# Splitting the refill of a buffer of expert shares into two halves, and storing the shares with two DMAs instead of one

## The chip, the cores and the metric

One Trainium2 chip with 8 cores. Every core runs the same program on its own four images, and no core talks to another. The metric is the device time in microseconds of the slowest core, the median over the runs shown.

## The reference

The input is x, 32 images of 64 channels by 56 by 56 pixels. First comes a pooled attention (queries from a 16 by 16 pooling, keys from four poolings, 8 heads), whose output is resized to 56 by 56 and added to x. Then each pixel is a token of 64 channels and goes through a mixture of 8 experts, of which the router picks two:

```python
logits = tokens.astype(jnp.float32) @ router_w.astype(jnp.float32).T
probs = jax.nn.softmax(logits, axis=-1)
rw, re = jax.lax.top_k(probs, TOP_K)
...
for e in range(E):
    h = jax.nn.gelu(tokens @ w1[e] + b1[e], approximate=False)
    y = h @ w2[e] + b2[e]
    out = out + combine[:, e:e + 1] * y
```

The kernel computes all 8 experts for every token and multiplies the hidden values of each expert by its share, which is zero for those not picked. Those shares are what the change is about.

## The kernel before

A core holds its four images as two pairs (PAIRS = 2); a pair fills the 128 partitions with 2 x 64 channels. A pair's 3136 pixels are cut into 7 chunks of 448, so the second stage has 14 chunks (ALL), numbered c = 0 to 13. The first stage (normalisation, pooling, attention) fills about the first 120 us; the second stage, one round per chunk, the rest.

A round of the second stage goes like this. The chunk is centred and given its logits (TensorE, L1195), the norm and the top two experts are found (VectorE L1359 to L1389, GpSimd L1433 to L1481, ScalarE), and the shares come out as a tile `share` with tokens on the partitions. TensorE transposes it (L1206, "rows"), and ScalarE copies 16 rows of the result, 2 images by 8 experts, into `exact` (L1291, in the step "shares"). The hidden layer lies with its 64 hidden channels of two experts on the 128 partitions, so each row of shares has to stand on 64 partitions. This is done through memory: `store_shares` writes the 16 rows of 448 floats into a scratch tensor in DRAM (L1557), and `spread_shares` reads them back with eight DMAs of 224 KB, each of which copies two rows onto 64 partitions (L1573). The target is one of two buffers of 8 units, `weights[0]` (in the tile `early`) for even chunks and `weights[1]` (in the tile `prob`) for odd ones. A unit u = 2e + b is expert pair e of image b; the even expert of the pair stands on partitions 0 to 63, the odd one on 64 to 127. Both halves of a buffer, units 0 to 3 and 4 to 7, have a semaphore of their own.

For each unit TensorE does the first layer in two matmuls (L1248), ScalarE the Gelu in place in PSUM (L1326), VectorE multiplies by the share (`weigh`, L1419), and TensorE does the second layer (L1270). `first` of unit u waits until VectorE has done unit u - 4 of the same chunk's count (four PSUM banks). `weigh` of units 0 and 4 waits for the semaphore of its half. At the end of a chunk VectorE adds the result to x (L1427), and the sync engine writes it out (L1588).

The order of the work on each engine is written out by hand: lists ORDER_PE, ORDER_ACT, ORDER_DVE, ORDER_POOL and ORDER_SP for the start, then BODY_PE and so on, repeated with the chunk number raised by one. The engines go through their lists in order, and a wait holds up all that stands behind it. The sync engine's body is `("spread", 3), ("store", 4), ("out", 1)`: the spread of a chunk, the store of the next, the output of a chunk that is done. In BODY_PE the step `("rows", 3)` stands behind `("first", 2, 4)`, in BODY_ACT `("shares", 3)` behind `("gelu", 2, 3)`. In ORDER_PE each "rows" of c stands behind ("first", c-1, 4) or ("first", c-1, 5).

The semaphores in play are `exact_ready` (one for each chunk whose rows are in `exact`), `stored` (16 for each DMA of a store), `weights_ready[slot][half]` (16 for each spread DMA) and `hidc_ready` (one for each unit that VectorE has multiplied, so 8 a chunk). ScalarE waits for `stored` before it writes `exact` again, two chunks later.

Of the kernel before, what the change touches and what calls it, by code (L numbers as in the profile page):

```python
# [22 lines left out]
F32 = mybir.dt.float32  # L23
# [11 lines left out]
CHUNK = PIX // CHUNKS  # L35
# [23 lines left out]
EXPERTS = 8  # L59
EPAIRS = EXPERTS // 2  # L60
UNITS = 2 * EPAIRS
# [32 lines left out]
def pool_spans():  # L94
# [146 lines left out]
    ("onorm", 1, 1),  # L241
]
ORDER_SP = [
    ("store", 0), ("spread", 0), ("sums_out", 1), ("sums_in", 1), ("store", 1), ("parts_out", 1), ("spread", 1),
    ("parts_in", 1), ("out", 0), ("store", 2), ("spread", 2), ("out", 1), ("store", 3), ("spread", 3), ("out", 2),
    ("store", 4), ("spread", 4), ("store", 5),
]
BODY_PE = [
    ("first", 2, 3), ("open", 2), ("first", 2, 4), ("rows", 3), ("first", 2, 5), ("second", 2, 0), ("first", 2, 6),
# [15 lines left out]
    ("low", 1), ("gap", 1), ("expert_shares", 1), ("scale", 2),  # L265
]
BODY_SP = [
    ("spread", 3), ("store", 4), ("out", 1),
]


# [59 lines left out]
def build(nc, t, out):  # L331
# [1 line left out]
    x_dram = t["x"].rearrange("(p b) c h w -> p (b c) (h w)", b=2)  # L333
    out_dram = out.rearrange("(p b) c h w -> p (b c) (h w)", b=2)

    rows_dram = nc.dram_tensor("rows", [2, 2 * EXPERTS, CHUNK], F32).ap()
    sums_dram = nc.dram_tensor("sums_rows", [4, 4 * NQ], F32).ap()
    parts_dram = nc.dram_tensor("parts_rows", [4, 4 * NQ], F32).ap()

    with ExitStack() as ctx:  # L340
        def sb(name, shape, dtype=F32):
            return ctx.enter_context(nc.sbuf_tensor(name, shape, dtype))

        def sem(name):
            return ctx.enter_context(nc.semaphore(name))
# [70 lines left out]
        exact = sb("exact", [128, 2, CHUNK])  # L416
# [4 lines left out]
        weights = (early[:, 0:UNITS * CHUNK].rearrange("p (u n) -> p u n", u=UNITS),  # L421
                   prob[:, 1, :, :, :, :].rearrange("p u a g q -> p (u a g q)")[:, 0:UNITS * CHUNK]
                   .rearrange("p (u n) -> p u n", u=UNITS))
# [41 lines left out]
        z_ready, hid_ready, hidc_ready, w2_done, y_ready, exact_ready = (  # L465
            sem(n) for n in ("z_ready", "hid_ready", "hidc_ready", "w2_done", "y_ready", "exact_ready"))
        stored = sem("stored")
        sums_out, sums_in, sums_inverted, parts_out, parts_in = (
            sem(n) for n in ("sums_out", "sums_in", "sums_inverted", "parts_out", "parts_in"))
        weights_ready = [[sem(f"weights_ready{slot}_{half}") for half in range(2)] for slot in range(2)]  # L470
# [8 lines left out]
        def after(engine, semaphore, count):  # L479
            if count > 0:  # L480
                engine.wait_ge(semaphore, count)
# [6 lines left out]
        def bank(b, parts, n, first=0):  # L488
            return ps[0:parts, b, first:first + n]

        def flat(a):
            n = len(a.shape)
            if n == 2:
                return a[:, :]
            return a[:, :, :].rearrange("p a b -> p (a b)") if n == 3 else \
                a[:, :, :, :].rearrange("p a b c -> p (a b c)")
# [684 lines left out]
        def chunk_at(c):  # L1181
            return c // CHUNKS, slice(c % CHUNKS * CHUNK, (c % CHUNKS + 1) * CHUNK)
# [103 lines left out]
        def shares_out(c):  # L1286
            act = nc.scalar
            after(act, shtr_ready, c + 1)
            rows = slice(64, 64 + 2 * EXPERTS)
            after(act, stored, 16 * (c - 1))  # L1290
            act.activation(exact[rows, c % 2, :], ps[rows, P_FC, 0:CHUNK], ACT.Copy).then_inc(exact_ready, 1)  # L1291
            act.activation(shares[:, c % RING, :], bank(P_FC, 128, CHUNK), ACT.Copy).then_inc(shares_ready, 1)

# [194 lines left out]
        def repeated(steps):  # L1488
            return [(s[0], c + s[1], *s[2:]) for c in range(ENTRY, ALL + 3) for s in steps if c + s[1] < ALL]
# [32 lines left out]
        @block.sync  # L1522
        def _(sp):
            def load(p, k):
                at = slice(k * CHUNK, (k + 1) * CHUNK)
                sp.dma_start(xp[:, p, at], x_dram[p, :, at]).then_inc(x_in[p][k], 16)

            def load_consts(consts, arrived):
                for dst, name in consts:
                    sp.dma_start(flat(dst), t[name]).then_inc(arrived, 16)  # L1530


            load(0, 0)
            sp.dma_start(center[:, 0:128], t["k_center"]).then_inc(center_in, 16)
            load(0, 1)
            sp.dma_start(misc[:, :], t["k_misc"]).then_inc(misc_in, 16)
            for k in range(2, CHUNKS):
                load(0, k)
            sp.dma_start(poolm[:, :], t["k_pool"]).then_inc(pool_in, 16)
            load_consts(conv_consts, conv_in)  # L1540
            for k in range(CHUNKS):
                load(1, k)
            load_consts(attn_consts, attn_in)
            for dst, name in ((raw_wq, "wq"), (raw_wk, "wk")):
                sp.dma_start(dst, t[name]).then_inc(attn_in, 16)
            for dst, name in raw_consts:
                sp.dma_start(dst, t[name]).then_inc(raw_in, 16)
            sp.dma_start(raw_resize, t["k_resize"]).then_inc(resize_in, 16)
            load_consts(expert_consts, expert_in)


            def store_shares(c):
                slot = c % 2
                sp.wait_ge(exact_ready, c + 1)
                for half in range(2):
                    after(sp, weights_ready[slot][half], 64 * (c // 2))
                sp.dma_start(rows_dram[slot], exact[64:64 + 2 * EXPERTS, slot, :]).then_inc(stored, 16)  # L1557


            def spread_shares(c):  # L1560
                slot = c % 2
                after(sp, hidc_ready, UNITS * (c - 1))
                if c == 0:
                    sp.wait_ge(proj_ready, PAIRS)
                    sp.wait_ge(vp_ready, PAIRS)
                if c == 1:
                    sp.wait_ge(pv_ready, 4 * PAIRS)
                sp.wait_ge(stored, 16 * (c + 1))
                for half in range(2):
                    for b in range(2):  # L1570
                        for odd in range(2):
                            first = EXPERTS * b + 4 * half + odd
                            sp.dma_start(weights[slot][64 * odd:64 * odd + 64, 4 * half + b:4 * half + b + 3:2, :],  # L1573
                                         rows_dram[slot, first:first + 3:2, :].partition_broadcast(64)
                                         ).then_inc(weights_ready[slot][half], 16)


            def run_sp(steps):
                for s in steps:
                    if s[0] == "store":  # L1580
                        store_shares(s[1])
                    elif s[0] == "spread":
                        spread_shares(s[1])
                    elif s[0] == "out":

                        p, at = chunk_at(s[1])
                        sp.wait_ge(y_ready, s[1] + 1)
                        sp.dma_start(out_dram[p, :, at], xp[:, p, at]).then_inc(out_done[s[1] % CHUNKS], 16)  # L1588
                    elif s[0] == "sums_out":

                        sp.wait_ge(osum_ready, 2 * PAIRS)
                        sp.dma_start(sums_dram, osum[HD:HD + 97:32, :, :].rearrange("p b n -> p (b n)")
                                     ).then_inc(sums_out, 16)
                    elif s[0] == "sums_in":

                        sp.wait_ge(sums_out, 16)
                        sp.dma_start(sums[:, 0, :], sums_dram.rearrange("j (r n) -> (j r) n", r=32)
                                     ).then_inc(sums_in, 16)
                    elif s[0] == "parts_out":

                        sp.wait_ge(sums_inverted, 1)
                        sp.dma_start(parts_dram.rearrange("j (r n) -> (j r) n", r=32), sums[:, 1, :]
                                     ).then_inc(parts_out, 16)
                    elif s[0] == "parts_in":

                        sp.wait_ge(parts_out, 16)
                        sp.wait_ge(dlog_ready, 2)
                        for j in range(4):
                            sp.dma_start(den[32 * j:32 * j + 32, :, :].rearrange("p b n -> p (b n)"),
                                         parts_dram[j, :].partition_broadcast(32)).then_inc(parts_in, 16)  # L1610

            run_sp(ORDER_SP + repeated(BODY_SP))
            for k in range(CHUNKS):

                sp.wait_ge(out_done[k], PAIRS * 16)
# [57 lines left out]
```

## Time and profile before

| | us |
|---|---|
| median of 3 runs | 309.0 (308.45 to 310.47) |
| the profiled execution | 309.36 |
| its span on the slowest core (core 6) | 307.4 |
| spans of the other cores | 294.9 to 303.3 |
| busy: TensorE matmul, VectorE, ScalarE, GpSimd | 258.9, 195.8, 172.0, 112.9 |

The span goes from the first to the last instruction of the core. Lines such as L1573 are lines of the kernel. PE is TensorE (PEld its weight load), DVE VectorE, ACT ScalarE, POOL GpSimd, SP the sync engine and SPq its queue, whose rows are the issues of DMAs. Tile names are those of the program: the spread into `weights[0]` appears as early<-rows, that into `weights[1]` as prob<-rows, and a `weigh` as prob<-ps,early or prob<-ps,prob.

### The profile page before, as it was taken

Reading aid. Unit: us, or ns where it says so; the run is one execution under the profiler, and the core shown is the slowest. Engines: PE = TensorE matmul, PEld = TensorE weight load, DVE = VectorE, ACT = ScalarE, POOL = GpSimd, SP = SyncE. Lnnn points to the kernel's source line nnn. Section 1 sums busy time; section 2 is a strip of 40 time slices with the busy share of each in tenths; the row PEclk is TensorE's granted clock in tenths of the full one; section 3 lists DMA queues with packets and bytes.
Section 4 is the critical chain, followed back from the end, with each engine's and each line's share of the span. In section 5 each row is a group of like instructions: output and inputs, shape, how many; then the busy total and the mean of one; then the engine's idle time right before and its main releaser. Section 6 shows DMA issues by size and latency. Waiting matters only on the chain.

```text
span 307.4 us, 4751 instructions; the slowest of 8 cores (294.9 to 307.4 us)
## 1 busy us (share of the span) xinstructions
PE 258.9 (84%) x1380; PEld 170.8 (56%) x1380; DVE 195.8 (64%) x478; ACT 172.0 (56%) x388; POOL 112.9 (37%) x228
## 2 busy tenths in 40 slices
PE   4698679679989987688889699879989989997955
PEld 4598659453648644454455456546556555554522
DVE  0624966893555574274669597576866957976533
ACT  1615964654830366746546476745857757767521
POOL 5006660670030044424353445433444454454000
PEclk9959679655975578979799999979999999999978
DMA  6998000000000000828785957749569677778690
GB/s 153 255 343 286 3 1 2 1 0 0 2 0 2 0 2 6 183 65 162 182 144 145 211 135 158 163 115 229 152 166 197 168 167 200 177 187 187 150 237 30
DMA packets 24129, 38.16 MB, mean 124 GB/s; under 512 B 3924, under 2 KB 23220, under 8 KB 23864
## 3 DMA queue, kind: packets, MB, share of 16 engines
q1 hardware_dynamic: 24104, 37.86, 51.6%
q8 instruction: 12, 0.20, 0.3%
q14 instruction: 13, 0.11, 0.2%
HBM read 34.20 MB, written 3.65 MB: 123 GB/s over the span
## 4 chain that ended last, share of the span: by engine, by line
PE 26%; issue 18%; POOL 16%; DMA 16%; ACT 9%; DVE 8%; SPq 5%; POOLq 0%; DVEq 0%
DMA prob<-rows 6%; POOL rstd L1436 5%; PE ps L598 4%; DMA early<-rows 4%; POOL uts L1443 4%; DMA poolm<-in_k_pool 4%; SPq L1573 4%; PE ps L1248 3%; DMA rows<-exact 3%; PE ps L1270 3%; PE ps L573 2%; DVE negmax L1081 2%; PE ps L527 2%; PE ps L700 2%; ACT uts L1299 2%
## 5 line engine op out<-in xcount | busy, mean ns | idle before, releaser
L1326 ACT ACTIVATE ps<-ps,b 128x448 f32<-128x448 f32 x112 | 64.7, 605 | 23.2 <-PE ps L1248 22.3
L1248 PE MATMUL ps<-us,w1h 128*128 128x448 f32 x112 | 50.3, 449 | 18.4 <-DVE prob L1419 17.9
L1270 PE MATMUL ps<-prob,w 128*64 128x448 f32 x224 | 55.3, 590 | 3.1 <-DVE prob L1419 3.1
L1248 PEld LDWEIGHTS ps<-us,w1h 128*128 128x128 f32 x112 | 22.2, 198 | 50.2 <-issue 47.5
L1419 DVE TENSOR_TENSOR prob<-ps,prob 128x448 f32<-128x448 f32 x56 | 33.2, 616 | 24.6 <-DMA prob<-rows 19.7
L1419 DVE TENSOR_TENSOR prob<-ps,early 128x448 f32<-128x448 f32 x56 | 32.9, 617 | 18.0 <-issue 8.4
L1248 PE MATMUL ps<-us,w1l 128*128 128x448 f32 x112 | 42.8, 383 | 0.0
L1443 POOL TENSOR_TENSOR uts<-sq,uts 112x512 fp32r<-112x512 f32 x14 | 18.0, 1286 | 23.0 <-ACT uts L1299 23.0
L889 ACT ACTIVATE prob<-ps 119x512 f32<-119x512 f32 (+1 forms) x32 | 17.6, 596 | 15.1 <-PE ps L534 15.0
L1270 PEld LDWEIGHTS ps<-prob,w 128*64 128x64 f32 x224 | 14.0, 140 | 20.8 <-issue 11.5
L573 PE MATMUL ps<-center,xp 128*112 128x128 f32 x112 | 21.5, 369 | 4.6 <-DMA center<-in_k_center 3.6
L573 PEld LDWEIGHTS ps<-center,xp 128*112 128x112 f32 x112 | 20.3, 262 | 6.2 <-DMA center<-in_k_center 3.6
L1436 POOL TENSOR_TENSOR rstd<-varr,misc 112x8 f32<-112x8 f32 x14 | 23.1, 1652 | 1.1
L1081 DVE TENSOR_REDUCE negmax<-ps 128x2 f32<-128x474 f32 x32 | 19.6, 643 | 5.7 <-PE ps L527 5.5
L1248 PEld LDWEIGHTS ps<-us,w1l 128*128 128x128 f32 x112 | 22.7, 202 | 0.5
L598 PE MATMUL ps<-poolm,xn 112*128 112x88 f32 (+3 forms) x112 | 17.1, 314 | 5.9 <-DVE xn L1033 3.2
L527 PE MATMUL ps<-qk 32*128 32x238 f32 x64 | 16.8, 415 | 5.0 <-DVE negmax L1081 4.9
L1433 POOL TENSOR_TENSOR varr<-ssq,misc 112x8 f32<-112x8 f32 x14 | 2.9, 206 | 48.6 <-DVE ssq L1387 48.6
L1195 PEld LDWEIGHTS ps<-center,xp 128*112 128x112 f32 x112 | 15.7, 192 | 8.8 <-DVE xp L1345 5.8
L598 PEld LDWEIGHTS ps<-poolm,xn 112*128 112x128 f32 x112 | 16.4, 229 | 6.5 <-DVE xn L1033 3.4
L1319 ACT ACTIVATE us<-ps 128x448 fp32r<-128x448 f32 x28 | 14.9, 543 | 7.8 <-PE ps L1233 7.7
L1195 PE MATMUL ps<-center,xp 128*112 128x144 f32 x112 | 18.8, 315 | 0.1
(134 smaller groups left out, 455.6 us busy)
## 6 DMA issues: line engine op xcount, KB each, us to landing
early<-rows SPq DMA_DIRECT2D x56, 224.0 KB, 5.8
prob<-rows SPq DMA_DIRECT2D x56, 224.0 KB, 5.7
xp<-in_x SPq DMA_DIRECT2D x14, 224.0 KB, 8.5
out_x<-xp SPq DMA_DIRECT2D x14, 224.0 KB, 2.1
prob<-in_k_resize SPq DMA_DIRECT2D x1, 1792.0 KB, 12.7
poolm<-in_k_pool SPq DMA_DIRECT2D x1, 1015.0 KB, 11.0
den<-parts_rows SPq DMA_DIRECT2D x4, 128.0 KB, 7.7
rows<-exact SPq DMA_DIRECT2D x14, 28.0 KB, 1.5
```

Source lines behind the costliest of these rows:

```text
L527: return nc.tensor.matmul(bank(score_bank(p, b, n), 128, NKE, 256 * g), qk[r, p, b, g, 128 * qt:128 * qt + 128], qk[r, p, b, g, NQ:NTE], s ...
L573: i = pe.matmul(bank(P_TOK[n % DEEP], TILE, 128, 128 * j), xp[:, p, at:at + TILE], center[:, 0:128], start=True, stop=True)
L598: i = pe.matmul(place.rearrange("p (a r) -> p a r", a=2)[:, :, 0:length], xn[:, (CHUNKS * p + k) % DEEP, 128 * j:128 * j + 128], poolm[:, ...
L889: act.activation(prob[0:n, b, u, a, :, :].rearrange("p g q -> p (g q)"), bank(exp_bank(p, b, m), n, 2 * NQ), ACT.Exp, scale=SCALE).then_in ...
L1081: dve.tensor_reduce(negmax[:, b, qt, row:row + 2], src, AX_X, ALU.max, negate=True).then_inc(max_ready, 1)
L1195: i = pe.matmul(bank((P_FA, P_FB)[j // 2], TILE, 144, 144 * (j % 2)), xp[:, p, at:at + TILE], center[:, :], start=True, stop=True)
L1248: i = pe.matmul(bank(P_Z[u % 4], 128, CHUNK), w[:, 128 * e:128 * e + 128], us[:, c % RING, b, :], start=(w is w1h), stop=(w is w1l))
L1270: pe.matmul(ps[C * b:C * b + C, P_Y, 0:CHUNK], w2[:, e, :], hidc[:, u % HIDC, :], start=False, stop=(e == EPAIRS - 1), skip_group_check=Tr ...
L1326: act.activation(z, z, ACT.Gelu, bias=b1[:, u // 2:u // 2 + 1]).then_inc(hid_ready, 1)
L1419: dve.tensor_tensor(hidc[:, u % HIDC, :], bank(P_Z[u % 4], 128, CHUNK), weights[c % 2][:, u, :], ALU.mult).then_inc(hidc_ready, 1)
L1436: pool.tensor_tensor(rstd2[:, :], varr[:, :], misc[0:TILE, M_NEGHALF:M_NEGHALF + G], ALU.pow).then_inc(rstd2_ready, 1)
L1443: pool.tensor_tensor(uts[:, :, :, C:2 * C].rearrange("p j b c -> p (j b) c"), ut[:, :, :, :].rearrange("p j b c -> p (j b) c"), uts[:, :, ...
```

## The change

The wait for the buffer is made for each half: half h of chunk c waits until 4h + 4 units of chunk c - 2 have been multiplied, where before the whole spread waited for all eight. The spread becomes two steps in the sync engine's lists, always next to each other. The scratch tensor is laid out as [slot][odd][unit][448] instead of [slot][row][448], so that the store becomes two DMAs of 8 rows, one for each image, and the count of `stored` is 32 a chunk. Inside a half the loops over `odd` and b change places, so the partition halves are filled in the order lower, lower, upper, upper instead of lower, upper, lower, upper.

```diff
 ORDER_SP = [
-    ("store", 0), ("spread", 0), ("sums_out", 1), ("sums_in", 1), ("store", 1), ("parts_out", 1), ("spread", 1),
...
+    ("store", 0), ("spread", 0, 0), ("spread", 0, 1), ("sums_out", 1), ("sums_in", 1), ("store", 1), ("parts_out", 1),
...
 BODY_SP = [
-    ("spread", 3), ("store", 4), ("out", 1),
+    ("spread", 3, 0), ("spread", 3, 1), ("store", 4), ("out", 1),
 ]
...
-    rows_dram = nc.dram_tensor("rows", [2, 2 * EXPERTS, CHUNK], F32).ap()
+    rows_dram = nc.dram_tensor("rows", [2, 2, UNITS * CHUNK], F32).ap()
...
-            after(act, stored, 16 * (c - 1))
+            after(act, stored, 32 * (c - 1))
...
             def store_shares(c):
...
-                sp.dma_start(rows_dram[slot], exact[64:64 + 2 * EXPERTS, slot, :]).then_inc(stored, 16)
-
-
-            def spread_shares(c):
+                for b in range(2):
+                    first = 64 + EXPERTS * b
+                    sp.dma_start(rows_dram[slot].rearrange("o (e b n) -> e o b n", b=2, n=CHUNK)[:, :, b, :],
+                                 exact[first:first + EXPERTS, slot, :]).then_inc(stored, 16)
+
+
+            def spread_shares(c, half):
                 slot = c % 2
-                after(sp, hidc_ready, UNITS * (c - 1))
+                after(sp, hidc_ready, UNITS * (c - 2) + 4 * half + 4)
...
-                sp.wait_ge(stored, 16 * (c + 1))
-                for half in range(2):
+                sp.wait_ge(stored, 32 * (c + 1))
+                for odd in range(2):
                     for b in range(2):
-                        for odd in range(2):
-                            first = EXPERTS * b + 4 * half + odd
-                            sp.dma_start(weights[slot][64 * odd:64 * odd + 64, 4 * half + b:4 * half + b + 3:2, :],
-                                         rows_dram[slot, first:first + 3:2, :].partition_broadcast(64)
-                                         ).then_inc(weights_ready[slot][half], 16)
+                        units = rows_dram[slot, odd, :].rearrange("(u n) -> u n", n=CHUNK)
+                        sp.dma_start(weights[slot][64 * odd:64 * odd + 64, 4 * half + b:4 * half + b + 3:2, :],
+                                     units[4 * half + b:4 * half + b + 3:2, :].partition_broadcast(64)
+                                     ).then_inc(weights_ready[slot][half], 16)
```

## Rows read from the trace of the kernel before

**Rows 1.** The page's part 4, the chain that ended last, by engine

```profile
PE 26%; issue 18%; POOL 16%; DMA 16%; ACT 9%; DVE 8%; SPq 5%; POOLq 0%; DVEq 0%
```

**Rows 2.** Waits on VectorE: waiter, releaser, us in total, times, longest

```profile
DVE prob L1419 <- DMA prob<-rows: 19.7, 7, 4.0
...
DVE prob L1419 <- ACT ps L1326: 7.9, 6, 1.8
...
DVE prob L1419 <- DMA early<-rows: 4.4, 4, 1.3
```

**Rows 3.** The chain that ended last, 265 to 289 us: start, us, what

```profile
272.39 0.63 DVE prob L1419
...
273.16 0.65 PE ps L1248 x2
273.81 0.40 PE ps L1206 x4
...
274.23 0.55 ACT exact L1291
...
274.79 1.51 DMA rows<-exact
...
276.37 0.58 SPq L1573
276.95 0.04 issue
276.99 0.61 SPq L1573
...
278.29 5.25 DMA early<-rows
...
283.62 0.64 DVE prob L1419
```

**Rows 4.** Waits of the sync queue, 140 to 300 us

```profile
SPq L1557 <- ACT exact L1291: 51.7, 12, 5.2
SPq L1568 <- DMA rows<-exact: 15.1, 12, 4.1
...
SPq L1573 <- DVE prob L1419: 0.9, 2, 0.5
```

**Rows 5.** Sync queue in order of time: start, us, what, count

```profile
203.68 0.31 SPq L1557 DMA_DIRECT2D rows<-exact  x1
204.04 0.42 SPq L1588 DMA_DIRECT2D out_x<-xp  x1
205.27 5.13 SPq L1573 DMA_DIRECT2D early<-rows  x8
215.69 0.31 SPq L1557 DMA_DIRECT2D rows<-exact  x1
216.04 0.42 SPq L1588 DMA_DIRECT2D out_x<-xp  x1
...
229.60 5.13 SPq L1573 DMA_DIRECT2D early<-rows  x8
```

**Rows 6.** VectorE in order of time: w(6,0), w(6,7) and w(8,0)

```profile
213.06 1.16 DVE L1419 TENSOR_TENSOR prob<-ps,early 128x448 f32<-128x448 f32 x2 [0.66 <-DMA early<-rows]
...
220.69 0.61 DVE L1419 TENSOR_TENSOR prob<-ps,early 128x448 f32<-128x448 f32 x1
...
237.28 0.62 DVE L1419 TENSOR_TENSOR prob<-ps,early 128x448 f32<-128x448 f32 x1 [1.68 <-ACT ps L1326]
```

**Rows 7.** Spread DMAs 3 to 5 of chunk 8, then of chunk 9

```profile
L1573 SPq DMA_DIRECT2D early<-rows x3: 607/607/607, 230.9 to 232.2; - x3
...
DMA to landing us min/median/max: 5.3/5.7/6.1
...
L1573 SPq DMA_DIRECT2D prob<-rows x3: 607/607/607, 242.6 to 243.9; - x3
...
DMA to landing us min/median/max: 4.9/5.6/6.3
```

**Rows 8.** Busy time by stretch: PE, PEld, DVE, ACT, POOL, clock, DMA, GB/s

```profile
205.00:217.00 12.00, 12.00 (x62) 8.02 (x61) 9.16 (x27) 7.97 (x18) 5.59 (x13) 0.93 0.78 174
217.00:229.00 12.00, 10.57 (x58) 6.33 (x56) 8.84 (x24) 7.67 (x18) 5.16 (x12) 1.00 0.72 175
229.00:241.00 12.00, 11.44 (x62) 7.33 (x61) 9.45 (x27) 8.34 (x19) 5.88 (x13) 1.00 0.81 176
```

**Rows 9.** All 14 stores: issue to landing

```profile
DMA to landing us min/median/max: 1.5/1.5/4.4
```

**Rows 10.** The page's part 3: packets, MB, share of 16 DMA engines

```profile
q1 hardware_dynamic: 24104, 37.86, 51.6%
```

More of the change, by code:

```diff
@@ L243 @@
 ORDER_SP = [
-    ("store", 0), ("spread", 0), ("sums_out", 1), ("sums_in", 1), ("store", 1), ("parts_out", 1), ("spread", 1),
-    ("parts_in", 1), ("out", 0), ("store", 2), ("spread", 2), ("out", 1), ("store", 3), ("spread", 3), ("out", 2),
-    ("store", 4), ("spread", 4), ("store", 5),
+    ("store", 0), ("spread", 0, 0), ("spread", 0, 1), ("sums_out", 1), ("sums_in", 1), ("store", 1), ("parts_out", 1),
+    ("spread", 1, 0), ("spread", 1, 1), ("parts_in", 1), ("out", 0), ("store", 2), ("spread", 2, 0), ("spread", 2, 1),
+    ("out", 1), ("store", 3), ("spread", 3, 0), ("spread", 3, 1), ("out", 2), ("store", 4), ("spread", 4, 0),
+    ("spread", 4, 1), ("store", 5),
 ]
@@ L1582, in run_sp @@
                     elif s[0] == "spread":
-                        spread_shares(s[1])
+                        spread_shares(s[1], s[2])
                     elif s[0] == "out":
```

## The prediction

> **What bounds the kernel now.** I read the chain of work that ended last first, then who waited for whom, then the rows of the sync queue and of VectorE in order of time. The page's own summary of the chain spreads it over many engines (PE 26%, "issue" 18%, POOL 16%, DMA 16%, SPq 5%) [rows 1], so the second half has to be read piece by piece. "Chunk" is the 448 pixels of one round; there are 14, and w(c,u) is the multiplication of unit u of chunk c on VectorE (L1419).
>
> VectorE waits before w(c,0), not between units: 19.7 us in 7 times for the odd chunks' spread, 4.4 us in 4 times for the even ones' [rows 2]. The profile names no DMA for chunks 0, 2 and 8. For chunk 8 it names ScalarE with 1.68 us, but w(8,0) starts at 237.28 [rows 6] and the fourth spread DMA of that chunk, issued about 231.5, lands after 5.7 us, at 237.2 [rows 7]: a tie. So in at least 12 of 14 rounds the fourth DMA is last or level with the last.
>
> The chain shows a closed loop [rows 3]. From w(11,0) at 272.39: TensorE's two first-layer matmuls and four transposes (273.16, 273.81), ScalarE's copy into `exact` (274.23), the store (274.79) with 1.51 us to landing, the spread's issues from 276.37, the fourth at 278.29 landing after 5.25, and w(12,0) at 283.62. That is 11.23 us: 2.40 to the store's issue, 1.58 to the spread's first issue, 7.25 from there. The other engines hang on this loop. Only TensorE is near it: in the 12 us from 205 it is busy 12.00 at a granted clock of 0.93, in the next two stretches 10.57 and 11.44 at 1.00 [rows 8]. In the first of these w(6,0) at 213.06 to the store at 215.69 takes 2.63 instead of 2.40 [rows 5, 6]: TensorE still had a backlog, worth 0.23 us.
>
> **The change part by part.** *The earlier start of half 0.* The spread of chunk c used to wait for all units of c-2; half 0 now waits for four of them. This is worth something only if that wait ends last. It never does. The store of chunk c stands ahead of its spread on the sync queue, and needs `exact` of chunk c, which ScalarE writes after TensorE's "rows" of chunk c. In ORDER_PE and BODY_PE "rows" of c stands behind ("first", c-1, 4) or later, which needs w(c-1,0), and VectorE does w(c-1,0) after w(c-2,7). So the old wait is over before the store is even issued: w(6,7) starts at 220.69 [rows 6] while the spread of chunk 8, the next into this buffer, starts at 229.60 [rows 5], 8.3 us after its end at 221.30. The waits of the sync queue agree: 51.7 us for `exact`, 15.1 us for the store's landing, 0.9 us in 2 times for VectorE [rows 4]. Those two cannot be the counter that the code waits for, by the order just given, and even if they were, 0.9 us is all there is to win. I take 0 (bounds -0.9 and 0).
>
> *The second store DMA.* Where one DMA moved 16 rows there are two of 8 rows, and every spread waits for both. The first goes out when the one did. The next issue behind a store starts 0.36 us later: 203.68 then 204.04, 215.69 then 216.04 [rows 5]. The store of before lands 1.5 us after its issue at the least and in the middle, 4.4 at most [rows 9]; nothing says that 8 rows land faster than 16, so the second lands 0.36 later than the one did. Its destination pattern has one dimension more; the spread's DMAs with two dimensions are issued in 0.61 us [rows 3] where the output's with one take 0.42 [rows 5], so up to 0.19 more is possible for it. With few rows I take 0.04 for this and for the extra packets. That is 0.40 us a round (bounds 0.1, if the second lands just behind the first, and 0.6). `out` and the rest of the queue follow 0.36 later, and `out` is issued and done before the spread starts (204.04 and 0.42 against 205.27), so it delays nothing.
>
> The Trainium skill ("DMA: Bandwidth & Descriptors", section "Why a DMA increments its semaphore by 16 and not by 1") says that a DMA of the sync queue runs on the largest number of DMA engines up to 16 that divides the slowest dimension of both sides: 16 before, and 4 for a pattern of 4 by 2 rows against 8 partitions. By that rule four engines carry four packets a round instead of one; at the page's mean, 51.6% of 16 x 307.4 us over 24104 packets = 105 ns [rows 10], the second store would land 0.1 to 0.3 us later still and the sum would be 1 to 4 us larger. The rows of before show no such store.
>
> *The spread's order and addresses.* The eight DMAs keep their size (224 KB) and their reading addresses, DMA by DMA: the new row number is 8 x odd + unit, and the loop over odd outside b walks rows 0,2; 1,3; 8,10; 9,11 as before. Only what stands in them differs: the second now fills partitions 0 to 63 again and the third the upper half, where the halves alternated before. Four landings in order of issue are about 1 us apart (231.5 + 5.7 = 237.2 and 232.2 + 6.1 = 238.3 [rows 7]) while issues are 0.65 apart, so the DMA engines set the pace once they run, and a change of pace would reach the fourth landing three times over. I take 0 (bounds -0.2 and +0.3 us a round).
>
> The Trainium skill ("SBUF — State Buffer", section "Door 1: The DMA port swizzle") states that partitions 0 to 63 reach only half of the DMA ports, about 218 GB/s. By that figure 224 KB into one half take 1.05 us, an estimate, against the 1.0 to 1.1 between landings here; two neighbours in one half would then lose at most the overlap at their border, the sum growing by 1 to 3 us.
>
> *The waits between half 0 and half 1.* Two more semaphore waits stand ahead of the fifth DMA; both are met. The chain has 0.04 to 0.06 us between issues, so some 0.05 us for half 1 alone. All 11 waits of VectorE that end with a spread come to 24.1 us [rows 2], and I found none of them ahead of w(c,4), so I put 0.1 us in all on it (bounds 0 and 14 x 0.05 = 0.7).
>
> **The sum.** 14 rounds have a store on the loop. Eleven at 0.40 = 4.4. Round 2's store took 4.4 us to land because it stood behind other transfers [rows 9]; there the second lands close behind: 0.1. Round 7 has TensorE's 0.23 us of backlog as cover: 0.17. Round 5's store is also a slow one: 0.25. With 0.1 for half 1 that is 5.0 us. The profiled execution took 309.36 us (span 307.4), so it would take 314.4; from the median of 309.0 it is 314.0 us.
>
> **The rivals.** *A, the forecast:* own range 312 to 317 (14 x 0.2, 14 x 0.6).
> *B, the second store is hidden.* The two stores land together behind what still stands in the DMA queue, or ScalarE and TensorE turn out to be level with the spread in more rounds than the tie of round 8 [rows 6, 7] and the busy TensorE of round 7 [rows 8]. For it: those two, and a store that was slow to land anyway in some rounds [rows 9]. Against: in the chain the spread starts 0.06 us after the store has landed, with nothing else that it waits for [rows 3]. 14 x 0.1: 310.4, or 309 to 311.5.
> *C, the spreads get slower too.* Neighbours in the same half, or a store on few DMA engines, at 0.3 us a round on top of A: 14 x 0.7 = 9.8, 319. For it: the DMA engines are 0.72 to 0.81 busy [rows 8] and set the landings. Against: the same bytes and addresses.
> *D, the new order is a gain.* In chunk 9 the third to fifth DMAs (issued 242.6, 243.3, 243.9) land after 4.9, 6.3 and 5.6 us, in issue order 247.5, 249.6, 249.5; in chunk 8 they land in even steps (5.3, 5.7, 6.1) [rows 7]. In line the fourth would land at 248.5, 1.1 us earlier. If that lag comes from the alternation of halves and goes with it, 7 odd rounds give back 7.7 us and the time is 309.0 + 5.0 - 7.7 = 306.3. It decides from 5.0 / 7 = 0.7 us a round. Against: even rounds have the same order without the lag, and the fourth DMA keeps its source and its destination.
> *E, the change does what it says and half 0 starts early* would need a spread that waits for VectorE; by the order of the code none does, so it has no chance of its own.
>
> **How the numbers follow.** A 0.60, B 0.18, C 0.14, D 0.08. A measurement of this kernel tells about 1% from no change, that is 305.9 to 312.1. C and nearly all of A are slower by more: 0.71. B, an edge of A and most of D lie within: 0.24. Some of D with B's cheap store is faster: 0.05. The range runs from the lower edge of B to C, 309 to 319; below it lies D, above it the upper half of C.
>
> **What would show it.** Right: two rows of the store 0.36 us apart, the spread starting some 1.9 to 2.0 us after the first of them instead of 1.58, the two halves of a spread without a gap, w(c,0) still waiting for its DMAs, rounds 0.4 us longer than before (11.6 where the chain has 11.23), and busy times unchanged. Wrong: a gap between the fourth and fifth spread DMA, or half 0 issued before `exact` of its chunk; a second store that lands with the first (B); landings of the fourth DMA later than 5.7 or 6.3 us after its issue (C), or below 5.6 in odd rounds (D).

## The result and the profile after

The changed kernel takes 322.35 us in the median of 4 runs (319.08 to 323.53), against 309.74 us for the kernel before in the same session. The ratio is 1.037 with an interval of 1.027 to 1.047: 3.7% slower. I had forecast slower, 314.0 us, with a range to 319; the measured time lies above that range.

The profiled execution took 321.88 us, with this on the page:

```profile
span 320.1 us, 4779 instructions; the slowest of 8 cores (310.1 to 320.1 us)
...
PE 260.2 (81%) x1380; PEld 170.6 (53%) x1380; DVE 197.1 (62%) x478; ACT 171.8 (54%) x388; POOL 114.5 (36%) x228
...
DMA packets 24017, 38.16 MB, mean 119 GB/s; under 512 B 3812, under 2 KB 23108, under 8 KB 23752
...
issue 22%; PE 22%; POOL 18%; DMA 13%; ACT 10%; DVE 9%; SPq 4%; POOLq 0%; DVEq 0%
```

Busy times are within 2 us of before on every engine, so the time went into waiting. Where, the waits of VectorE say (waiter, releaser, us in total, times, longest):

```profile
DVE prob L1420 <- DMA prob<-rows: 27.3, 7, 4.4
...
DVE prob L1420 <- DMA early<-rows: 8.7, 4, 3.0
DVE prob L1420 <- ACT ps L1327: 8.2, 7, 2.3
```

36.0 us of waiting for the spreads, where [rows 2] had 24.1. The sync queue in order of time shows what is late:

```profile
217.92 1.32 SPq L1562 DMA_DIRECT2D rows<-exact  x2
219.28 0.43 SPq L1593 DMA_DIRECT2D out_x<-xp  x1
220.59 6.21 SPq L1578 DMA_DIRECT2D prob<-rows  x8
231.40 1.32 SPq L1562 DMA_DIRECT2D rows<-exact  x2
232.76 0.43 SPq L1593 DMA_DIRECT2D out_x<-xp  x1
234.07 5.19 SPq L1578 DMA_DIRECT2D early<-rows  x8
```

Two things answer to [rows 5]. The spread still starts when its store has landed and both halves go out as one row of eight, so the earlier wait of half 0 never comes into play. And the two stores together take 1.32 us to issue, where the one took 0.31. From the first store's issue to the spread's it is 234.07 - 231.40 = 2.67 us, where [rows 3] has 276.37 - 274.79 = 1.58. The view of the tile `exact` gives the 28 stores together (ns at the least, in the middle, at the most):

```profile
L1562 SPq DMA_DIRECT2D rows<-exact x28: 592/636/739, 117.7 to 299.3; - x28
```

Each takes 0.64 us to issue. The chain has the same loop as before, here from w(12,0) on:

```profile
290.85 5.28 DMA early<-rows
...
296.20 0.64 DVE prob L1420
...
296.97 0.65 PE ps L1249 x2
297.62 0.40 PE ps L1207 x4
...
298.04 0.54 ACT exact L1292
```

```profile
298.61 1.32 SPq L1562 DMA_DIRECT2D rows<-exact  x2
```

From w(12,0) at 296.20 to the store at 298.61 is 2.41 us, the 2.40 of [rows 3].

**A measure for the experiments.** A round is cut at three points that each trace gives: the issue of the (first) store, the issue of the first spread DMA, and w(c,0). I read these on several cores and worked out means and medians. On all eight cores w(0,0) to w(13,0) takes 161.7 us before and 175.7 after, 14.0 more. In rounds 1 to 13 the mean from store to spread goes from 1.94 to 2.76 us, 10.7 us in all; that from spread to w(c,0) from 7.58 to 7.75, 2.2 us; the rest, 1.1 us, lies from w(c,0) to the next store, most of it in chunk 0 (4.7 to 5.6). The first store goes out 0.4 us earlier than before, on average. The cores of one half of the chip were slower than usual in the profiles of e5 to e7, so the table of the experiments takes cores 0 to 3 of every profile.

### The profile page after: what moved, and what is told of

Its sections match the earlier page's. It is cut to its first block, busy times and chain, and to the rows that moved or that the text cites. A ratio compares the mean times of both kernels' runs of the same rounds, so it can differ in the third digit from the quotient of the medians.

```text
span 320.1 us, 4779 instructions; the slowest of 8 cores (310.1 to 320.1 us)
## 1 busy us (share of the span) xinstructions
PE 260.2 (81%) x1380; PEld 170.6 (53%) x1380; DVE 197.1 (62%) x478; ACT 171.8 (54%) x388; POOL 114.5 (36%) x228
## 2 busy tenths in 40 slices
DMA packets 24017, 38.16 MB, mean 119 GB/s; under 512 B 3812, under 2 KB 23108, under 8 KB 23752
## 4 chain that ended last, share of the span: by engine, by line
issue 22%; PE 22%; POOL 18%; DMA 13%; ACT 10%; DVE 9%; SPq 4%; POOLq 0%; DVEq 0%
DMA prob<-rows 6%; POOL rstd L1437 5%; POOL uts L1444 4%; DMA early<-rows 4%; PE ps L599 4%; DMA poolm<-in_k_pool 3%; SPq L1578 3%; PE ps L1249 2%; PE ps L574 2%; DVE prob L1420 2%; PE ps L528 2%; DVE negmax L1082 2%; DVE sq L1405 2%; PE ps L1271 2%; ACT uts L1300 2%
## 5 line engine op out<-in xcount | busy, mean ns | idle before, releaser
L1249 PE MATMUL ps<-us,w1h 128*128 128x448 f32 x112 | 51.3, 458 | 29.2 <-DVE prob L1420 29.2
L1271 PE MATMUL ps<-prob,w 128*64 128x448 f32 x224 | 56.9, 605 | 3.4 <-DVE prob L1420 3.4
L1249 PE MATMUL ps<-us,w1l 128*128 128x448 f32 x112 | 43.8, 391 | 0.0
L574 PE MATMUL ps<-center,xp 128*112 128x128 f32 x112 | 20.0, 352 | 5.5 <-DMA center<-in_k_center 3.5
L1292 ACT ACTIVATE exact<-ps 16x448 f32<-16x448 f32 x14 | 7.5, 537 | 30.2 <-PE ps L1207 30.2
L574 PEld LDWEIGHTS ps<-center,xp 128*112 128x112 f32 x112 | 19.0, 247 | 7.0 <-DMA center<-in_k_center 3.5
L1196 PEld LDWEIGHTS ps<-center,xp 128*112 128x112 f32 x112 | 15.6, 192 | 8.8 <-DVE xp L1346 5.1
L599 PE MATMUL ps<-poolm,xn 112*128 112x88 f32 (+3 forms) x112 | 15.4, 292 | 6.0 <-DVE xn L1034 3.8
```

The source lines that it names most:

```text
L574: i = pe.matmul(bank(P_TOK[n % DEEP], TILE, 128, 128 * j), xp[:, p, at:at + TILE], center[:, 0:128], start=True, stop=True)
L599: i = pe.matmul(place.rearrange("p (a r) -> p a r", a=2)[:, :, 0:length], xn[:, (CHUNKS * p + k) % DEEP, 128 * j:128 * j + 128], poolm[:, ...
L1196: i = pe.matmul(bank((P_FA, P_FB)[j // 2], TILE, 144, 144 * (j % 2)), xp[:, p, at:at + TILE], center[:, :], start=True, stop=True)
L1249: i = pe.matmul(bank(P_Z[u % 4], 128, CHUNK), w[:, 128 * e:128 * e + 128], us[:, c % RING, b, :], start=(w is w1h), stop=(w is w1l))
L1271: pe.matmul(ps[C * b:C * b + C, P_Y, 0:CHUNK], w2[:, e, :], hidc[:, u % HIDC, :], start=False, stop=(e == EPAIRS - 1), skip_group_check=Tr ...
```

## The experiments

Each was timed beside the kernel before on its chip. The table has the ratio of times with its interval, and from one profiled execution the values of cores 0 to 3, in us. "Store to spread" is the median of chunks 3 to 12, "spread to w0" the mean of chunks 1 to 13, "w(0,0) to w(13,0)" the mean of the cores. Where two values stand, the first is that of the even-numbered cores and the second that of the odd ones. A single profiled execution tells the last column to some 2 us only: e7, whose time is that of the kernel before, differs from it by 2.2 there. Several ratios rest on two or three runs, so the ratios of different sessions do not add up to a tenth of a per cent; the intervals between stores, spreads and w(c,0) are the firmer evidence.

| kernel | ratio | one store's issue | store to spread | spread to w0 | w(0,0) to w(13,0) |
|---|---|---|---|---|---|
| before | 1 | 0.31 | 1.61 | 7.57 | 162.0 |
| the change | 1.037 (1.027 to 1.047) | 0.64 | 2.67 | 7.72 | 175.0 |
| e1 two plain stores | 1.013 (1.002 to 1.023) | 0.29 | 1.79, 2.01 | 7.60 | 165.1 |
| e2 one patterned store | 1.040 (1.024 to 1.055) | 0.68 | 2.14 | 7.93 | 170.6 |
| e3 stores alone | 1.053 (1.043 to 1.063) | 0.64 | 2.66 | 7.56 | 170.8 |
| e4 all but the stores | 1.022 (1.011 to 1.032) | 0.31 | 1.61 | 7.77 | 165.2 |
| e6 order alone | 1.012 (1.007 to 1.017) | 0.31 | 1.60 | 7.77 | 166.6 |
| e7 split alone | 1.000 (0.995 to 1.006) | 0.31 | 1.61 | 7.67 | 164.2 |
| e8 change, plain stores | 1.026 (1.016 to 1.036) | 0.28 | 1.79, 2.02 | 7.93 | 171.2 |
| e5 pairs | 0.976 (0.968 to 0.984) | 0.31 | 3.35 | 5.64 | 160.4 |
| e10 pairs again | 0.983 (0.972 to 0.994) | 0.31 | 3.24 | 5.38 | 154.4 |
| e9 pairs, store from ScalarE | 0.985 (0.973 to 0.996) | 0.31 | 3.97 | 5.42 | 159.4 |

**e1, two plain stores.** Is it the number of DMAs and of DMA engines, or the pattern, that makes a store dear? (With this edit the count of `stored` goes to 32 a chunk; those lines are left out here.)

```diff
-                sp.dma_start(rows_dram[slot], exact[64:64 + 2 * EXPERTS, slot, :]).then_inc(stored, 16)
+                for b in range(2):
+                    first = EXPERTS * b
+                    sp.dma_start(rows_dram[slot, first:first + EXPERTS, :],
+                                 exact[64 + first:64 + first + EXPERTS, slot, :]).then_inc(stored, 16)
```

> The kernel before with its one store (16 rows, 0.31 us to issue) cut into two DMAs of 8 neighbouring rows, a one-dimensional pattern on 8 partitions; the spreads as before. Theory K (a store that runs on fewer than 16 DMA engines is dearer to issue, some 0.64 us as in the changed kernel): both stores take about 0.64 us to issue, from the first store's issue to the spread's 2.6 us instead of 1.6, and the time is about 14 us above before. Theory P (the two-dimensional pattern is what makes the issue dear): 0.31 us each, 1.95 us from store to spread, about 5 us above before, as the prediction had it.

The stores of e1, all 28 on core 2, then all 28 on core 1, then one round on the sync queue of core 2 (the view ends inside the spread, hence its x2):

```profile
L1559 SPq DMA_DIRECT2D rows<-exact x28: 268/280/346, 120.2 to 290.5; - x28
...
L1559 SPq DMA_DIRECT2D rows<-exact x28: 267/356/434, 116.9 to 279.6; - x28
```

```profile
216.25 0.62 SPq L1559 DMA_DIRECT2D rows<-exact  x2
216.91 0.36 SPq L1591 DMA_DIRECT2D out_x<-xp  x1
218.06 2.46 SPq L1576 DMA_DIRECT2D prob<-rows  x2
```

Theory P holds for the issue, and theory K falls. When the rows are neighbours the first DMA of 8 rows takes 0.27 us to issue; the second takes 0.29 on the even-numbered cores and 0.42 on the odd ones, for which I have no cause. The spread starts 0.15 to 0.21 us later than before on the even cores and 0.39 to 0.40 later on the odd ones. So the price that the prediction had put on the second store (0.40) is met on the odd cores and is twice too high on the even ones. The time, 1.3% or some 4 us above before, fits the loss that was forecast, but its interval (0.2 to 2.3%) is wide.

**e2, one patterned store.** One DMA again, 16 rows, but into 8 by 2 rows; the spreads then read two neighbouring rows.

```diff
-                sp.dma_start(rows_dram[slot], exact[64:64 + 2 * EXPERTS, slot, :]).then_inc(stored, 16)
+                sp.dma_start(rows_dram[slot].rearrange("(o x) n -> x o n", o=2),
+                             exact[64:64 + 2 * EXPERTS, slot, :]).then_inc(stored, 16)
...
-                            first = EXPERTS * b + 4 * half + odd
+                            first = EXPERTS * odd + EPAIRS * b + 2 * half
...
-                                         rows_dram[slot, first:first + 3:2, :].partition_broadcast(64)
+                                         rows_dram[slot, first:first + 2, :].partition_broadcast(64)
```

> The kernel before with one store of all 16 rows, but into a scratch laid out by odd and even rows, so that its destination is a pattern of 8 by 2 rows; the spreads read two neighbouring rows each. Theory K and theory P both expect one issue of about 0.64 us and a spread 0.3 to 0.4 us later, 4 to 5 us above before; if K alone holds the issue is as long as a single one of e1, if both add up it is longer. A rival (the price is in having two DMAs, not in the issue of each) expects 0.31 us and no change.

```profile
L1557 SPq DMA_DIRECT2D rows<-exact x14: 672/683/779, 120.6 to 293.6; - x14
```

A single patterned store is as dear as each of the change's, 0.68 us against 0.31, and the spread starts 0.53 us later: 0.37 in the issue and 0.16 behind it. The rival that blamed the count of DMAs falls. So does what was left of theory K: the packets under 512 B are 3924 in e1 with 28 stores and 3812 here with 14 stores, which is 8 a store in both, and yet the issue takes 0.27 to 0.42 us there and 0.68 here. The time rose by more than expected, 4.0% instead of 4 to 5 us (1.5%): the spreads are slower as well, 7.93 us to w(c,0) instead of 7.57. They now read two neighbouring rows, so the time of e2 is not that of the store alone; the store's share was not separated from it. Its issue time does not depend on that.

**e3, the stores alone.** The change's layout and stores, with one wait and the old order of the spread.

```diff
-            def spread_shares(c, half):
+            def spread_shares(c):
...
-                after(sp, hidc_ready, UNITS * (c - 2) + 4 * half + 4)
+                after(sp, hidc_ready, UNITS * (c - 1))
...
-                for odd in range(2):
+                for half in range(2):
                     for b in range(2):
+                        for odd in range(2):
```

> The changed kernel's layout and its two stores, with the spread as before: one wait for the whole buffer, halves of the partitions alternating. Theory S (all of the loss is the stores): as the changed kernel, 12 to 13 us above before, stores of 0.64 us, 2.67 us from store to spread. Rival O (the order lower, lower, upper, upper or the split waits cost part of it): clearly below the changed kernel.

```profile
209.04 1.31 SPq L1561 DMA_DIRECT2D rows<-exact  x2
210.40 0.43 SPq L1593 DMA_DIRECT2D out_x<-xp  x1
211.73 1.28 SPq L1578 DMA_DIRECT2D early<-rows  x2
```

(The view ends inside the spread.) The stores alone bring the time to 322.63 us, the level of the change, with 2.66 us from store to spread. Spread to w(c,0) stays at 7.56. By the time theory S would hold in full: the ratio of 1.053 even stands above the 1.037 of the change, another session's, though the intervals touch. The traces say that it holds for the larger part: in w(0,0) to w(13,0) e3 has 170.8 us on these cores where the change has 175.0, which leaves room for a second cost.

**e4, everything but the stores.** The diff is against the changed kernel.

```diff
-                for b in range(2):
-                    first = 64 + EXPERTS * b
-                    sp.dma_start(rows_dram[slot].rearrange("o (e b n) -> e o b n", b=2, n=CHUNK)[:, :, b, :],
-                                 exact[first:first + EXPERTS, slot, :]).then_inc(stored, 16)
+                sp.dma_start(rows_dram[slot], exact[64:64 + 2 * EXPERTS, slot, :]).then_inc(stored, 16)
```

(with the row numbers of the old layout in the spread)

> The split waits and the new order of the spread on the old layout, with the one store of before. Theory S: the same time as before within 1%, the spread starts 1.57 us after the store as before, its two halves stand next to each other, and w(c,0) waits as long as before. Rival O: slower by several us, with fourth landings later than 5.7 (even chunks) or 6.3 us (odd). Rival D (the lag of the fourth DMA in odd chunks goes): up to 7 us faster.

Theory S in its strict form falls: 2.2% slower, though the store is the old one and the spread starts as early as before. The time sits between spread and w(c,0), 7.77 instead of 7.57. So something in order or waits costs 0.2 us a round. Two runs part them. On cores 0 to 3 the growth of w(0,0) to w(13,0) in e3 (8.8 us) and in e4 (3.2) makes 12.0 together, near the 13.0 of the change.

**e6, the order alone, and e7, the split waits alone.**

```diff
                 for half in range(2):
-                    for b in range(2):
-                        for odd in range(2):
+                    for odd in range(2):
+                        for b in range(2):
```

> The kernel before with only the order of the spread DMAs of a half changed to lower, lower, upper, upper. Theory O (neighbours in one half of the partitions slow each other): over all cores and chunks the time from the spread's first issue to w(c,0) grows by 0.2 to 0.3 us from 7.58, 3 to 4 us in all. Theory W (the loss of e4 comes from the split waits): 7.58 as before and no change.

For e7 the kernel before gets the change's two steps for the spread and `after(sp, hidc_ready, UNITS * (c - 2) + 4 * half + 4)`, with nothing else changed.

> The kernel before with only the wait for the buffer split by halves; order and store as before. Theory O: no change, from the spread's first issue to w(c,0) 7.6 us. Theory W: that time grows by 0.2 to 0.3 us and the kernel is 3 to 4 us slower. Neither expects a gain: the counter of the units is never the last wait.

The order is the second cost. The spread of chunk 8 on core 0, all eight DMAs, first in the kernel before, then in e6:

```profile
L1573 SPq DMA_DIRECT2D early<-rows x8: 579/607/611, 226.4 to 231.0; - x8
...
DMA to landing us min/median/max: 3.5/4.8/5.9
```

```profile
L1573 SPq DMA_DIRECT2D early<-rows x8: 579/607/608, 226.4 to 230.9; - x8
...
DMA to landing us min/median/max: 3.9/5.4/6.7
```

Worked out over 15 even chunks of cores 0 to 2 (chunks 4 to 12), the eight DMAs land 3.83, 4.86, 5.93, 6.96, ... 10.91 us after the first issue before, a DMA every 1.01 us, and 3.85, 4.95, 6.04, 7.13, ... 11.35 in e6, one every 1.07. The first lands alike, the fourth 0.17 later, the eighth 0.44 later. The edit of e6 changes two things: which half of the partitions a DMA fills, and in which order the rows in DRAM are read (0,2; 8,10; 1,3; 9,11 instead of 0,2; 1,3; 8,10; 9,11). The other runs part the two. The change reads in the old order and fills in the new one, and its eighth DMA lands at 11.32; e3 reads in the new order and fills in the old one, and there it lands at 10.92. So it is the halves that count: neighbours in one half of the partitions slow each other. By the port rule of the Trainium skill named in the prediction ("SBUF — State Buffer", "Door 1: The DMA port swizzle"), 224 KB into one half take 1.05 us, an estimate; the 1.07 between neighbours in one half agrees with that, and the 1.01 of alternating halves lies just under it. e7 costs nothing measurable in time, 1.000, and gains nothing either. (Its traces show 7.67 against 7.57 from spread to w(c,0), for which I have no cause; with one execution each, a tenth of a microsecond there may mean nothing.)

**e8, the change with plain stores.** The diff of e4 against the changed kernel, with e1's two stores in place of the one.

> The change with the one thing taken away that theory P blames: two stores of 8 rows, but into neighbouring rows (a one-dimensional pattern, 0.28 us to issue), on the old layout; split waits and new order kept. If the parts add up: 1.9 to 2.0 us from store to spread, 7.8 from spread to w(c,0), first to last w(c,0) about 7 us longer than before (2.8 of e1 plus 4.3 of e4), half of what the change costs.

2.6% slower, some 8 us, with 1.79 and 2.02 us from store to spread as in e1. The first to last w(c,0) grows by 9.2 us on these cores, and by 8.1 over all eight, where 7 were expected. The parts add up roughly. Without the pattern the ratio is 1.026 instead of 1.037, in different sessions and with intervals that overlap; what the pattern costs is told by the interval from store to spread, 2.67 us with it.

**e5, pairs.** If the loop through store and spread bounds the stage, then w(c,0) should wait for less. Each DMA now carries units 2e and 2e+1 of one partition half, with a semaphore for each pair (the declaration of these semaphores and the store's wait for them follow it, and are left out here):

```diff
-                for half in range(2):
-                    for b in range(2):
-                        for odd in range(2):
-                            first = EXPERTS * b + 4 * half + odd
-                            sp.dma_start(weights[slot][64 * odd:64 * odd + 64, 4 * half + b:4 * half + b + 3:2, :],
-                                         rows_dram[slot, first:first + 3:2, :].partition_broadcast(64)
-                                         ).then_inc(weights_ready[slot][half], 16)
+                for e in range(EPAIRS):
+                    for odd in range(2):
+                        first = 2 * e + odd
+                        sp.dma_start(weights[slot][64 * odd:64 * odd + 64, 2 * e:2 * e + 2, :],
+                                     rows_dram[slot, first:first + EXPERTS + 1:EXPERTS, :].partition_broadcast(64)
+                                     ).then_inc(weights_ready[slot][e], 16)
...
-            if u % 4 == 0:
-                dve.wait_ge(weights_ready[c % 2][u // 4], 64 * (c // 2 + 1))
+            if u % 2 == 0:
+                dve.wait_ge(weights_ready[c % 2][u // 2], 32 * (c // 2 + 1))
```

> The kernel before with the spread's eight DMAs grouped by pair of units (units 2e and 2e+1 together, one DMA for each partition half) and a semaphore for each pair, so that w(c,0) waits for two DMAs instead of four. If the loop through store and spread is what bounds the second stage, w(c,0) comes up to 2 landings of 1.0 us earlier, until the path through TensorE and ScalarE (rounds of 11.2 to 11.6 us) takes over: 7 odd rounds gain 0.8 to 1 us each, the even ones 0.1 to 0.4, in all 5 to 9 us faster. If the bound lies elsewhere: within 1%.

It is faster than the kernel before: by 2.4%, and by 1.7% in a second session (e10). w(c,0) comes 5.64 us after the spread instead of 7.57, 1.9 less, as two landings fewer should give. But most of that is given back: from store to spread it now takes 3.35 us instead of 1.61. One round of e10 on the sync queue, and the landings of its stores from 160 us on:

```profile
223.64 0.31 SPq L1557 DMA_DIRECT2D rows<-exact  x1
223.99 0.42 SPq L1587 DMA_DIRECT2D out_x<-xp  x1
226.57 5.02 SPq L1572 DMA_DIRECT2D early<-rows  x8
```

```profile
DMA to landing us min/median/max: 1.5/3.6/4.8
```

The store follows w(c,0) as before, but w(c,0) is earlier, and the spread of its chunk still drains. Over chunks 3 to 12 of cores 0 to 3 the store of e10 is issued 2.9 us ahead of the last landing of that spread, in the middle, and lands 0.2 us behind it. In the kernel before it is issued only 0.7 us ahead of that landing. The 1.5 us from the issue of a store, first before and then in e10 (the last three numbers are the clock, the busy share of the DMA engines and GB/s):

```profile
215.69:217.19 1.50, 1.50 (x8) 0.81 (x5) 1.26 (x5) 1.50 (x3) 1.14 (x1) 1.00 0.27 82
```

```profile
223.64:225.14 1.50, 1.50 (x7) 0.52 (x4) 1.43 (x7) 1.50 (x3) 1.36 (x1) 1.00 0.96 192
```

**e9, the store from another queue.** e5 with this, and with nothing left in `store_shares` on the sync queue:

```diff
             act.activation(exact[rows, c % 2, :], ps[rows, P_FC, 0:CHUNK], ACT.Copy).then_inc(exact_ready, 1)
+            act.wait_ge(exact_ready, c + 1)
+            for e in range(EPAIRS):
+                after(act, weights_ready[c % 2][e], 32 * (c // 2))
+            act.dma_start(rows_dram[c % 2], exact[rows, c % 2, :]).then_inc(stored, 16)
```

> e5 with the store issued from ScalarE's own DMA queue right behind the copy into exact. In e5 the store stands behind the spread that is still draining, so from its issue to the next spread it takes 3.4 us in the middle instead of 1.6. Theory Q (it waits in the queue's own order): on another queue it lands after some 2 us again, the spread starts 1 to 1.5 us earlier, and what is left is the path through TensorE and ScalarE: 2 to 6 us faster than e5. Rival E (the DMA engines themselves are full, and the store shares them whatever its queue is): no gain over e5, and ScalarE loses the 0.3 us of each issue, 0 to 4 us slower than e5.

> e5 once more, beside e9 on the same chip: 2 to 3% faster than before, its first spread DMA 3.4 us behind the store, w(c,0) 5.5 us behind that.

Rival E holds: 305.0 us against 304.0 for e10 on the same chip, no gain. All 14 stores of e9:

```profile
L1295 ACTq DMA_DIRECT2D rows<-exact x14: 308/309/347, 121.3 to 282.4; - x14
...
DMA to landing us min/median/max: 1.5/3.8/6.6
```

On a queue of its own the store lands no sooner, 3.8 us in the middle, again behind the last landing of the spread (by 0.6 us in the middle of cores 0 to 3). So it is not the order in the queue that holds it; that it is the busy DMA engines fits the share of 0.96 above.

## Why the prediction was wrong, point by point

**The bound: right.** The second stage hangs on the loop from w(c,0) through store and spread. What lengthens that loop shows in the time (e3, e6, less surely e1), and what shortens it is a gain until the store meets the spread that still drains (e5).

**The earlier start of half 0, taken as 0: right.** The spread is still released by the landing of its store, and the split waits alone (e7) have a ratio of 1.000.

**The second store DMA: right in kind, wrong in size. This is the step that failed.** The prediction said "With few rows I take 0.04 for this and for the extra packets. That is 0.40 us a round (bounds 0.1 ... and 0.6)". Measured is 2.67 - 1.61 = 1.06 us a round in the middle. It is made up of the first store's issue, 0.64 instead of 0.31, for which the prediction had charged nothing, so that the second goes out 0.68 later instead of 0.36; of the second's own issue, again 0.33 longer; and of 0.05 us from its end to the spread (2.67 - 1.32 = 1.35, before 1.61 - 0.31 = 1.30). A second DMA of the plain kind costs some 0.2 us on the even cores and 0.4 on the odd ones in e1, against the 0.40 of the sum. The error was to price the pattern from the difference between two DMAs of 128 pieces of 1792 B (0.61 and 0.42) and to scale it down for few rows, when the runs show no such shrinking: 0.64 us for 8 rows, 0.68 for 16, 0.61 for 128. Its bound of 0.19 was no bound. A row with few rows and a stride on one side stood in the trace of before, on the sync queue:

```profile
126.64 0.61 SPq L1592 DMA_DIRECT2D sums_rows<-osum  x1
```

This DMA writes four rows, from partitions that lie 32 apart, and takes 0.61 us to issue. Its pattern is not that of the new stores, but it shows that few rows need not be a cheap issue. With 0.61 for each store the sum would have had 0.36 + 0.30 + 0.30 = 0.96 us a round and some 12 us in all, 321, an estimate.

**The order of the spread, taken as 0 with a bound of 0.3: too low.** It costs 0.15 to 0.2 us a round, inside the bound, and 1.2% by itself (e6). Rival C named it, and its 319 us came nearer than the forecast, but in part by luck: it took 0.3 us a round for the spreads where they cost 0.2, and like the forecast it had nothing for the long issues of the stores, which are most of the loss.

**The addresses and the lag of the fourth DMA: right that they stay.** Over the 18 odd chunks from 3 on of cores 0 to 2 the fourth lands 8.09 us after the first issue before and 8.27 in e6, some 1.9 us behind the third (6.14, 6.40) in both where the others are about 1 us apart. Rival D has nothing for it. What causes the lag stays open.

**The waits between half 0 and half 1: right.** From the end of the fourth issue to the fifth it takes 0.10 us in the middle (0.13 on average) with the split waits, in the change, e4, e7 and e8, where it takes 0.04 without them. The prediction had 0.05 us for half 1 alone.

**Rival B: wrong for most rounds.** Over the eight cores the interval from store to spread grows by 0.95 to 1.08 us in ten of the rounds 1 to 13. It is hidden where the old store was slow to land anyway: in round 2 the interval shrinks from 4.38 to 3.71 us, in round 5 it grows by 0.24 only (2.58 to 2.82), in round 1 by 0.64.

**The rule on the number of DMA engines.** The packets under 512 B fall from 3924 to 3812, by 112 = 14 x 8: each pair of stores posts 8 small packets where one store posted 16. By the rule of the Trainium skill ("DMA: Bandwidth & Descriptors", "Why a DMA increments its semaphore by 16 and not by 1"), 4 engines for each of two stores, the trace agrees. The 0.05 us above, from the end of the issues to the spread, is what this can have cost in the change, less than the 0.1 to 0.3 in the prediction.

**The sum.** On eight cores 10.7 us of the 14.0 lie in the stores, 2.2 in the spreads, 1.1 between w(c,0) and the next store. The forecast had 4.9 for the stores of all 14 rounds. The missing part is the patterned issues, 1.06 us instead of 0.40 in an ordinary round; the order's 2 us come on top. The relief taken off for three rounds was there: round 2 paid nothing at all (forecast 0.1), round 5 paid 0.24 (forecast 0.25), and in round 7 the store goes out 0.37 us sooner behind w(6,0) than before (2.78 to 2.41 us, forecast 0.23).

## What to carry to other kernels

In these runs a store that scatters its rows is paid at the issue, by the shape of its pattern and not by its bytes: write rows next to each other and let the reader pick them apart, or look up the issue time of the nearest DMA with the same kind of pattern, however small, before it goes on a path that is waited for. Read such intervals core by core: one median over all cores would hide the two values of e1. Splitting a wait helps only where that wait ends last; the sync queue's own waits say so before anything is built. Where a loop runs through memory, shorten what the first consumer waits for, and expect the next transfer in the loop to meet the drain of the last one.

## What the runs showed of the hardware that was not expected

The issue of a DMA on the sync queue took 0.27 us for 8 neighbouring rows, 0.31 for 16, 0.64 for 4 by 2 rows and 0.68 for 8 by 2. The second of two such plain stores in a row took 0.29 us on the even-numbered cores and 0.42 on the odd ones (e1, e8). Spread DMAs that alternate between the two halves of the partitions landed every 1.01 us, in pairs to the same half every 1.07, whichever way round the rows in DRAM were read. A store of 28 KB behind a draining spread landed after 3.6 us on the same queue and after 3.8 on another (DMA engines 0.96 busy), against 1.5 where it was issued only 0.7 us ahead of the spread's last landing (0.27 busy).
